# A state-space and feed-forward layer: the last body's products on one engine, its diagonal part in two PSUM banks, its epilogue chunk by chunk

**Trace summary.** One profiled execution on the slowest core, in us unless ns is written; L12 is line 12 of the kernel. 1 busy time (PEld: TensorE's weight loads), 2 busy tenths in 40 slices (PEclk: granted clock), 3 DMA queues, 4 the chain that ended last, 5 costly groups with the idle time before them and its releaser, 6 DMA issues.

```text
span 887.5 us, 14490 instructions
## 1 busy us (share of the span) xinstructions
PE 792.7 (89%) x5300; PEld 550.4 (62%) x5369; DVE 611.6 (69%) x975; ACT 535.8 (60%) x1029; POOL 285.1 (32%) x329
## 2 busy tenths in 40 slices
PE   0969979999899989999899989999899988998785
PEld 0458856667566856667566856667566865667333
DVE  6536746886668857886668857886768847776655
ACT  0455277754867467754867467754867467754762
POOL 4351132502442132502442132502442132403432
PEclk9989999999999999999999999999999999999967
DMA  4172200030102120030102120030102110030000
GB/s 152 49 247 47 32 25 1 8 55 26 49 7 37 23 72 1 9 56 27 48 7 38 22 72 1 9 55 26 49 6 36 24 48 1 9 55 26 25 1 24
DMA packets 33526, 33.42 MB, mean 38 GB/s; under 512 B 11312, under 2 KB 28464, under 8 KB 33072
## 3 DMA queue, kind: packets, MB, share of 16 engines
q1 hardware_dynamic: 33456, 32.50, 15.8%
HBM read 23.81 MB, written 8.68 MB: 37 GB/s over the span
## 4 chain that ended last, share of the span: by engine, by line
PE 76%; DVE 7%; ACT 5%; issue 4%; DMA 3%; another core or an unknown queue 1%; POOL 1%; SPq 0%; DVEq 0%; ACTq 0%; POOLq 0%
PE ps L558 33%; PE ps L580 17%; PE ps L618 9%; PE ps L599 4%; PE ps L749 4%; PE ps L757 3%; ACT lm L913 2%; DMA spline_w<-wv 1%; PE ps L626 1%; DVE y L1074 1%; DVE xnt_l L1097 1%; ACT lm L915 1%; PE ps L571 1%; PE ps L518 1%
## 5 line engine op out<-in xcount | busy, mean ns | idle before, releaser
L913 ACT ACTIVATE lm<-ps 128x512 f32<-128x512 f32 x256 | 151.7, 592 | 129.8 <-PE ps L599 83.4
L385 DVE TENSOR_TENSOR lm<-lm,gm 128x512 f32<-128x512 f32 x200 | 145.0, 729 | 103.4 <-ACT lm L915 103.4
L915 ACT ACTIVATE lm<-lm 128x512 f32<-128x512 f32 x256 | 161.8, 632 | 8.0
L618 PE MATMUL ps<-lm,xpad 128*32 128x128 f32 x2048 | 110.6, 291 | 26.3 <-DVE y L1074 16.4
L1086 DVE SCALAR_TENSOR_TENSOR acc<-pre,cw,acc 128x512 f32<-128x512 f32 x144 | 121.6, 845 | 9.6 <-ACT halo L868 9.5
L580 PE MATMUL ps<-wdn,inter 128*128 128x256 f32 x512 | 121.7, 380 | 0.4
L827 ACT ACTIVATE th<-ps 128x512 f32<-128x512 f32 x96 | 57.0, 594 | 94.3 <-PE ps L558 92.9
L558 PE MATMUL ps<-xnt_h,wgu_h 128*128 128x512 f32 x256 | 111.5, 436 | 0.1
L385 POOL TENSOR_TENSOR lm<-lm,gm 128x512 f32<-128x512 f32 x56 | 73.6, 1315 | 116.5 <-ACT lm L915 116.5
L618 PEld LDWEIGHTS ps<-lm,xpad 128*32 128x32 f32 x2048 | 42.4, 109 | 106.1 <-issue 74.3
L580 PEld LDWEIGHTS ps<-wdn,inter 128*128 128x128 f32 x512 | 96.8, 190 | 14.1 <-issue 1.4
(11 more groups left out here) (177 smaller groups left out, 1275.3 us busy)
## 6 DMA issues: line engine op xcount, KB each, us to landing
e_sb<-e_rows SPq DMA_DIRECT2D x64, 128.0 KB, 5.0
xin<-in_hidden_states SPq DMA_DIRECT2D x16, 256.0 KB, 3.9
res<-in_hidden_states SPq DMA_DIRECT2D x16, 256.0 KB, 3.2
out<-res SPq DMA_DIRECT2D x16, 256.0 KB, 2.3
spline_w<-wv SPq DMA_DIRECT2D x3, 1032.0 KB, 8.7
segl<-a_parts SPq DMA_DIRECT2D x96, 8.0 KB
segr<-a_parts SPq DMA_DIRECT2D x96, 8.0 KB
raw_in<-in_in_proj_w SPq DMA_DIRECT2D x1, 1376.0 KB, 6.6
```

The costliest lines, as they stand in the source:

```text
L385: return eng.tensor_tensor(slot, slot, gm[:, k // G, :].unsqueeze(1).broadcast_to([P, 4, P]), ALU.mult)
L618: last = nc.tensor.matmul(py[32 * j:32 * j + 32, (g // 2) * P:(g // 2 + 1) * P], xpad[:, q % 2, head(g, j), :], lm[:, k % 4, j * P:(j + 1) ...
L913: nc.scalar.activation(slot, pseg[k % 2][:], ACT.Relu).then_inc(sm["seg_read"], 1)
L915: nc.scalar.activation(slot, slot, ACT.Exp, scale=-1.0).then_inc(sm["l_ready"], 1)
```

**Starting point.**

- median of three runs: 887.29 us
- profiled execution, its span: 889.32 us, 887.5 us
- mean granted clock of TensorE: 0.973
- TensorE products, weight loads: 792.7 us (89%), 550.4 us (62%)
- VectorE, ScalarE, GpSimd: 611.6 us (69%), 535.8 us (60%), 285.1 us (32%)
- Relu and Exp of one slot (lines 913, 915): 592 ns, 632 ns
- product by gm on VectorE, on GpSimd (line 385): 729 ns, 1315 ns
- granted clock from 818 to 832 us, 832 to 846, 846 to 860, 860 to 872, 872 to 888: 1.00, 0.80, 0.74, 0.78, 0.71

**Task.**

```python
xn = _layernorm(x, axis=-1)
x = x + attn(xn, ...) + ffn(xn, ...)
# attn, with heads of 16 features; the kernel uses chunks of 128 tokens
M = G * L                     # L = exp(segment sums), one 128x128 matrix for each of 32 heads
y = Y_diag + Y_off + D_res    # Y_diag = M @ xdt, Y_off = C @ state, scaled; D_res = D * xs
y = y * silu(gate)
var = mean(y * y, axis=-1)
y = y * rsqrt(var + EPS) * norm_w
return y @ out_proj_w.T
```

**Modification.** In the last body (part A absent, r = NST - 1): all products by gm run on VectorE; the diagonal part of odd chunks goes to PSUM bank 2; the residual evacuation moves from slot 5 to slot 8. The epilogue is done for one chunk at a time, that of chunk q - 1 inside the slots of chunk q: VectorE sums and gates, ScalarE squares, TensorE sums the squares over all features (four products with a column of ones into bank 3) and makes the output products for the chunk, ScalarE copies the sums, GpSimd scales, VectorE adds to the residual. Each batch is stored when its last chunk is done. The other bodies are as before.

```diff
+def pool_m(r):
+    return POOL_M if r < NST - 1 else ()
...
+        def py_of(r, q):
+            return psum[2] if r == NST - 1 and q % 2 else py
...
+            def store_last():
+                for b in range(BATCH):
+                    sp.wait_ge(sm["fin_done"], NQ - BATCH + b + 1)
+                    sp.dma_start(out_st[b, NST - 1], res[:, b * HB:(b + 1) * HB, :]).then_inc(sm["st_out"], 16)
...
# TensorE
             def yd(r, k):
...
+                    if q == 1 and r == NST - 1:
+                        pe.wait_ge(sm["pj_dve"], N_DVE * NST)
+                        pe.wait_ge(sm["pj_act"], N_ACT * NST)
+                    elif q:
+                        pe.wait_ge(sm["y_sum"], NQ * r + q - (r == NST - 1))
...
+            def out_last(r, q):
+                c, n = cols(q), block_of(q)
+                if q == 0:
+                    pe.wait_ge(sm["evac_done"], NST)
+                pe.wait_ge(sm["y_gated"], XB * r + q + 1)
+                pe.wait_ge(sm["sq_ready"], XB * r + q + 1)
+                for j in range(XB):
+                    last = nc.tensor.matmul(psum[3][:, n:n + 1], acc[:, q, j * P:(j + 1) * P], ones[:, 0:1],
+                                            start=(j == 0), stop=(j == XB - 1))
+                last.then_inc(sm["ss_psum"], 1)
+                for j in range(XB):
+                    last = nc.tensor.matmul(pd[n // 2][:, n % 2, :], y[:, j, c], wo[:, j, :],
+                                            start=(j == 0 and n % 2 == 0), stop=(j == XB - 1), skip_group_check=True)
+                last.then_inc(sm["o_used"], 1)
...
+                        if g == 6 and q and not A:
+                            out_last(r, q - 1)
...
+                if not A:
+                    yd(r, NQ * G - 2)
+                    yd(r, NQ * G - 1)
+                    out_last(r, NQ - 1)
+                    return
...
# ScalarE
+            def square_last(r, q):
+                if q == 0:
+                    act.wait_ge(sm["u_ready"], CB * NST)
+                act.wait_ge(sm["y_gated"], XB * r + q + 1)
+                nc.scalar.activation(acc[:, q, :].rearrange("p (j l) -> p j l", j=XB), y[:, :, cols(q)], ACT.Square,
+                                     scale=0.5).then_inc(sm["sq_ready"], 1)
+            def sum_last(r, q):
+                n = block_of(q)
+                act.wait_ge(sm["ss_psum"], r + q + 1)
+                nc.scalar.activation(ss_sb[:, n:n + 1], psum[3][:, n:n + 1], ACT.Copy).then_inc(sm["ss_ready"], 1)
...
+                    if not A and q and k < NQ * G:
+                        if g == 4:
+                            square_last(r, q - 1)
+                        if g == 7:
+                            sum_last(r, q - 1)
...
# VectorE
+            def gate_last(r, q):
+                c = cols(q)
+                dve.wait_ge(sm["y_sum"], NQ * r + q + 1)
+                for j in range(XB):
+                    st.did(V.scalar_tensor_tensor(y[:, j, c], u[:, j, c], dsk[:, j:j + 1], y[:, j, c],
+                                                  ALU.mult, ALU.add))
+                st.wait()
+                V.tensor_tensor(y[:, :, c], y[:, :, c], gz[:, :, c], ALU.mult).then_inc(sm["y_gated"], 1)
+            def add_last(r, q):
+                n = block_of(q)
+                dve.wait_ge(sm["o_used"], XB * r + q + 1)
+                dve.wait_ge(sm["rms_ready"], r + q + 1)
+                V.scalar_tensor_tensor(res[:, n, :], pd[n // 2][:, n % 2, :], rms[:, n:n + 1], res[:, n, :],
+                                       ALU.mult, ALU.add).then_inc(sm["fin_done"], 1)
...
-                        if k not in POOL_M:
+                        if k not in pool_m(r):
                             dve.wait_ge(sm["l_ready"], 32 * r + k + 1)
                             times_cb(V, k).then_inc(sm["m_dve"], 1)
                         if g == YD_LAG - 1 and q:
                             y_sum(r, q - 1)
+                        if not A and g == 2 and q:
+                            gate_last(r, q - 1)
+                        if not A and g == 5 and q > 1:
+                            add_last(r, q - 2)
...
-                        if k == RESIDUAL_SLOT:
+                        if k == (RESIDUAL_SLOT if A else 8):
...
+                if not A:
+                    y_sum(r, NQ - 1)
+                    gate_last(r, NQ - 1)
+                    add_last(r, NQ - 2)
+                    add_last(r, NQ - 1)
+                    return
...
# GpSimd
+            def scale_last(r, q):
+                n = block_of(q)
+                c = slice(n, n + 1)
+                pool.wait_ge(sm["ss_ready"], r + q + 2)
+                link(Gp.tensor_tensor(rms[:, c], ss_sb[:, c], eps_n[:, c], ALU.add))
+                link(Gp.tensor_tensor(rms[:, c], rms[:, c], half_neg[:, c], ALU.pow))
+                Gp.tensor_scalar(rms[:, c], rms[:, c], 0.5 * INTER ** 0.5, None,
+                                 ALU.mult).then_inc(sm["rms_ready"], 1)
...
                     if B and g == 0:
                         decayed_x(r, q)
+                        if not A and q > 1:
+                            scale_last(r, q - 2)
...
+                if not A:
+                    scale_last(r, NQ - 2)
+                    scale_last(r, NQ - 1)
+                    return
```

More of the change, by code:

```diff
@@ L113, with m_by_dve, block_of @@
 BY_ACT = ("DT", "X")
-def m_by_dve(k):
-    return sum(i not in POOL_M for i in range(k + 1))
+def pool_m(r):
+    return POOL_M if r < NST - 1 else ()
+def m_by_dve(r, k):
+    before = r * sum(i not in POOL_M for i in range(NQ * G))
+    return before + sum(i not in pool_m(r) for i in range(k + 1))
+def block_of(q):
+    return cols(q).start // P
 def pj_index(B, kind, j):
@@ L367, in mamba_ffn_kernel @@
         o_psum y_off s_psum s_decayed s_ready y_sum
-        y_gated sq_ready sqs_ready ss_psum ss_ready rms_ready evac_done po_free
+        y_gated sq_ready sqs_ready fin_done ss_psum ss_ready rms_ready evac_done po_free
         act_step dve_step pool_step""".split()
@@ L437, in store @@
                 sp.wait_ge(sm["st_out"], 32 * (r + 1))
+            def store_last():
+                for b in range(BATCH):
+                    sp.wait_ge(sm["fin_done"], NQ - BATCH + b + 1)
+                    sp.dma_start(out_st[b, NST - 1], res[:, b * HB:(b + 1) * HB, :]).then_inc(sm["st_out"], 16)
+                sp.wait_ge(sm["st_out"], 32 * NST)
             def load_res(s):
@@ L486, in _ @@
             load_res(NST - 1)
-            store(NST - 1)
+            store_last()
         @block.tensor
@@ L605, in yd @@
                 q, g = divmod(k, G)
-                if k in POOL_M:
+                if k in pool_m(r):
                     pe.wait_ge(sm["m_pool"], len(POOL_M) * r + POOL_M.index(k) + 1)
                 else:
-                    pe.wait_ge(sm["m_dve"], m_by_dve(NQ * G - 1) * r + m_by_dve(k))
+                    pe.wait_ge(sm["m_dve"], m_by_dve(r, k))
                 if g == 0:
                     pe.wait_ge(sm["xpad_ready"], NQ * r + q + 1)
-                    if q:
-                        pe.wait_ge(sm["y_sum"], NQ * r + q)
+                    if q == 1 and r == NST - 1:
[3 more added lines that the diff above has]
+                        pe.wait_ge(sm["y_sum"], NQ * r + q - (r == NST - 1))
                     else:
@@ L617, in yd @@
                 for j in range(4):
-                    last = nc.tensor.matmul(py[32 * j:32 * j + 32, (g // 2) * P:(g // 2 + 1) * P],
+                    last = nc.tensor.matmul(py_of(r, q)[32 * j:32 * j + 32, (g // 2) * P:(g // 2 + 1) * P],
                                             xpad[:, q % 2, head(g, j), :], lm[:, k % 4, j * P:(j + 1) * P],
@@ L934, in body @@
                         nc.scalar.activation(dl[:], acum[:], ACT.Exp).then_inc(sm["exp_acum"], 1)
+                if not A:
+                    square_last(r, NQ - 1)
+                    sum_last(r, NQ - 1)
+                    return
                 for kind, j in tail(ACT_TAIL, A, B):
@@ L1073, in y_sum @@
                 dve.wait_ge(sm["y_off"], NQ * r + q + 1)
-                V.tensor_tensor(y[:, :, cols(q)], y[:, :, cols(q)], py[:].rearrange("p (a l) -> p a l", a=XB),
+                V.tensor_tensor(y[:, :, cols(q)], y[:, :, cols(q)], py_of(r, q)[:].rearrange("p (a l) -> p a l", a=XB),
                                 ALU.add).then_inc(sm["y_sum"], 1)
+            def gate_last(r, q):
[12 more added lines that the diff above has]
+                                       ALU.mult, ALU.add).then_inc(sm["fin_done"], 1)
             tapped = {}
@@ L1342, in body @@
                     q, g = divmod(k, G)
-                    if B and k in POOL_M:
+                    if B and k in pool_m(r):
                         pool.wait_ge(sm["l_ready"], 32 * r + k + 1)
```

**Predicted.** ScalarE was taken to set the slots' floor, with the epilogue on the path. The end falling from 18.95 to about 10.9 us (8 us off) and a draw in the slots gave 879.5 us, range 874.5 to 884.5.

**After the run.** The kernel now needs 0.91% more time.

The changed kernel took 894.48 us (median of 4 runs, 890.89 to 894.8) beside 886.84 us for the kernel before: a ratio of 1.0091, with a 95% interval of 1.0054 to 1.0129. It is slower by 0.9%, where 879.5 us had been forecast.

What follows compares the result with a forecast made beforehand.

Steps and rivals of the forecast that it cites:

- The block: Column sums and output products on TensorE ahead of the next segment product: up to 1.05 + 2.44 us.
- The draw in the slots: In the last body's 32 slots, some 6 us gained and some 6 us lost, so no net change.
- three in-slot epilogues: Three chunks' epilogues in the loop: about 0.65 + 0.17 us on ScalarE each, plus say 1.3 us waiting for TensorE.
- the gate on VectorE: In the slots, ScalarE's waits for the gate, named only as part of stalls over 4.5 us per epilogue.
- The end: From the last sum into y to the span's end: 18.95 us becomes about 10.9, 8 us off.
- the last chunk on TensorE: Behind the last sum into y: column sums at most 1.05 us, one chunk's output products at most 2.44 us.
- The store behind the last add: At the span's end, behind the last residual add: the store takes 3.34 us.
- The way to the other side: Each in-loop epilogue stalls ScalarE's chain over 4.5 us, giving about 890 us; chance of slower 0.04.
- The 13 us in which ScalarE idled: In the slots before the change, ScalarE idled 6.9 us for TensorE and 6.4 us for another releaser.

Runs made afterwards that it cites:

- second pair of traces: The changed kernel and the kernel before, both unedited, profiled again on one chip: changed 894.18 us, ratio 1.0092; before 884.27 us, ratio 0.9992.
- first trace after: The first profiled execution of the changed kernel, with no further edit: 890.89 us, all 32 slots in 61.61 us.

**Why the prediction was wrong.**

**The main cause of the loss** is that each epilogue put into the slots holds up the chain that feeds ScalarE in two places, for 6 to 7 us in all, where about 2 had been assumed. One place is the block of column sums and output products, which TensorE has to work off ahead of the next segment product. The other is just ahead of it, where the gate stands in VectorE's order. In two profiled executions of the changed kernel chunks 1 to 3 took 20.1 and 22.0 us longer than in a kernel with only the second bank and all products by gm on VectorE. The gap between the Relu ahead of each block and the one behind it makes 9.9 and 12.6 us of that; the three gaps ahead of each block make the other 10.1 and 9.4 us. (These also hold a square of 0.63 us on ScalarE, and once the 1.27 us of the residual evacuation, which only moved there from the first chunk.) In the second pair of traces the slots so took 17.7 us more than in the kernel before and the end 6.6 us less, which leaves 11.1 us of loss.

**The block.** The gap at a block was 3.5 to 6.4 us, where 1.2 us is the pace without one; in the worst, ScalarE waited 5.17 us for TensorE. With three quarters of these products left out in the slots, the 32 slots took 52.1 us instead of 61.6 and 64.8. With all of them kept but issued in five pieces over five slots, the slots took 52.0 us and the kernel 0.9987 (0.9970 to 1.0004) of the kernel before, instead of 1.0092 (1.0067 to 1.0117); its ten executions took 881.5 to 885.1 us, the thirteen of the changed kernel 889.2 to 895.0. Half clock makes the block worse: at full clock it took 1.05 + 1.97 us, at half clock 1.87 + 3.62 to 3.76 us, so about 3.0 against 5.4 us. In the trace with five pieces the clock was higher as well (1.00 in two chunks that had 0.81 and 0.90), so the share of the order and the share of the clock in its gain stay open.

The Trainium skill says of this, in "TensorE: Matmul & The Clock Gate", section "The mechanism", that matmuls start and end in program order without reordering. The trace agrees: a segment product whose bank ScalarE had emptied by 852.5 us started at 859.95, behind the block's products, which had started from 854.67 on.

**The draw in the slots was the step that failed.** It set some 6 us gained by the second bank and by products moved off GpSimd against some 6 us for three in-slot epilogues, with ScalarE waiting "say 1.3 us each" for TensorE. Neither side holds. The second bank and the products on VectorE alone, with the old epilogue, gave 47.06 - 43.69 = 3.4 us in the slots against a second trace of the kernel before, and made the kernel 2.9 us faster (ratio 0.9954, 0.9927 to 0.9980). Against the trace that the prediction read they would make 7.7 us, but that execution, of 889.32 us, was among the longest of its kernel (882.8 to 890.6 us over 31 later executions). The three epilogues cost 61.61 - 43.69 = 17.9 us in one trace and 64.76 - 43.69 = 21.1 us in the other, so 6.0 to 7.0 us each. The block was assumed to take up to 1.05 + 2.44 us and to show for 1.3 us of that. It took 3.0 to 5.4 us, and 2.2 to 5.3 us of it showed: the segment products are at most two banks ahead of ScalarE, and that hid little.

**What the draw gave no price is the gate on VectorE.** It was named only as a way to a slower kernel. Sum, skip terms and gate product go ahead of the next product by gm in VectorE's order, and TensorE waits for that product: 2.29 us in one place of the changed kernel, 1.18 us in the same place with the skip terms left out. That kernel, with its blocks of sums and products as they were, took 882.8 us, 0.9981 (0.9958 to 1.0003) of the kernel before, and its slots 53.5 us, 8.1 us less than in the first trace of the changed kernel. The gaps ahead of the blocks were 6.2 us shorter and those at the blocks 3.2 us, because the clock stayed up in that trace; the first chunk took 1.3 us more. So the gate is a second cost, of about the size of the block's, and how far the two act through the clock stays open. VectorE's extra products are no cost: the kernel with them and the second bank alone was the fastest measured, 880.91 us.

**The end came out nearly as predicted.** From the last sum into y to the end of the span 18.95 us was to become 10.9; it was 11.7 and 11.85 us, against 18.47 in the second trace of before. The term mis-sized is that of the last chunk on TensorE, 1.05 + 2.44 us assumed and 1.83 + 3.51 us measured, at half clock for most of it. The store behind the last add gave some of it back, with 2.6 us instead of 3.34.

**The way to the other side was named and came true.** It was put as stalls of over 4.5 us for each in-slot epilogue, by the waits for the gate and for TensorE, and 890 us. By the forecast's own terms 4.5 us each is only the break-even, 13.5 us against 8 at the end and 6 in the slots, and 890 us takes about 5.6 us each. The stalls were 6.0 to 7.0 us each, and the kernel took 894 us. The forecast had given a slower kernel a chance of 4%, so this mechanism was seen but weighed far too low.

**Even without the block in one piece the epilogue did not pay.** Issued in five pieces it cost 51.95 - 43.69 = 8.3 us in the slots and gave 18.53 - 12.10 = 6.4 us behind them, against products and banks alone. The 13 us in which ScalarE idled in the trace that the prediction read were no free room for it: with the second bank and the products alone its waits for segment sums were 6.1 us, and in a chunk of 10.00 us it was then busy 9.13 us.

**What to carry to other kernels.**

Before work is moved into a loop whose pace is set by a chain over several engines, take the length of the longest piece that goes ahead of the chain's next instruction in an engine's order, subtract only what the buffers hold, and count the rest in full. Do so for every engine of the chain: here VectorE's gate cost about as much as TensorE's block. Then cut the work into pieces shorter than a slot. Engine time that is idle because of a wait is not room for other work if the same change removes the wait. And read the clock of the stretch: durations on TensorE that come from a stretch at full clock nearly doubled here at half clock, from 3.0 to 5.4 us for the block.

**What was not expected of the hardware.**

TensorE's granted clock fell to its lower level (1.2 of 2.4 GHz) for parts of the last body in every trace, though TensorE was busy in most of it: with the products in five pieces it was 0.77 in a chunk where TensorE was busy 11.54 of 14.70 us, and 1.00 in the next with 10.65 of 12.90 us. (The same products count as busy for longer at half clock, so the two shares can't be set side by side as amounts of work.) In the first trace after, TensorE stood idle for 2.29 us up to 850.22, and its clock was at the lower level from 851.5 to 858.2 us, across most of the second block. A wait of 1.97 us for the same releaser at 862.73, in the trace with a quarter of the products, was followed by no fall. Where the low stretches fell differed from trace to trace of the same kernel. The slots of the kernel before took 51.4 us in one trace and 47.1 us in the other, which had fewer low stretches.

The four skip-term operations took 1.13 or 1.14 us in all where GpSimd ran beside none of them or only the end of the last, and 1.93 us where GpSimd's decay of the state ran beside them: one of the four then took 1.14 us by itself instead of 0.34. From the timeline of the second trace after, from 850 us:

```profile
849.25 1.25 POOL L1416 TENSOR_TENSOR state<-state,etot 128x512 f32<-128x512 f32 x1 [0.36 <-PE ps L790]
...
849.50 1.14 DVE L1153 SCALAR_TENSOR_TENSOR y<-u,dsk,y 128x128 f32<-128x128 f32 x1
```

The Trainium skill, in "SBUF — State Buffer", section "SBUF: two separate sides", says that VectorE and GpSimd share a pair of ports which one instruction holds to its end while the other blocks. The rows agree: the operation ended at 850.64, just behind the GpSimd instruction's end at 850.50.
